# Sparse attention stage: weighted values summed on VectorE, five output products for ten, a zero group among the scores

## The chip, the core and the metric

The kernel runs on one NeuronCore of a Trainium2 chip. The metric is the device time of one execution in microseconds, median of three runs. Two layers of attention and feed-forward run as one program; the change touches the first stage, the sparse attention of layer 0, which fills roughly the first 160 us of some 807.

## What is computed

The input is 8 sequences of 256 tokens with 128 features, 16 heads of 8 features. In the first stage each token looks at itself and at the tokens 1, 2, 4, ..., 128 places back. All other keys have score 0, not minus infinity, so they all share one weight. The reference, cut to this stage:

```python
raw = jnp.einsum('blhd,bmhd->bhlm', q, k)
scores = jnp.where(mask, raw, 0.0) / scale          # mask: m == l, or m == l - 2**k
attn = jax.nn.softmax(scores, axis=-1)
out = jnp.einsum('bhlm,bmhd->blhd', attn, v).reshape(Bx, Lx, Dx)
x = layernorm(x + out @ Wo.T + bo)
```

After it come a top-2 mixture of experts with a capacity, a second attention, a third attention with a second mixture of experts, each with its normalisation.

## The kernel before

The program is written out by hand, one instruction stream per engine, with semaphores between them. In the first stage the unit of work is one sequence b (256 tokens, features on the partitions). For it:

- `project` (TensorE, lines 1234 to 1242) makes q, k and v, `evacuate` (ScalarE) copies them out of PSUM, with the sum of v over the tokens in `vsum`.
- `products` (GpSimd, line 452) multiplies q with k shifted by each of the nine offsets (`OFFSETS`, 0, 1, 2, ..., 128; NO = 9) into `prod`. Its nine instructions start when `scores` of the sequence before is done with `prod`.
- `scores` (TensorE, line 1252) sums each product over the features of a head: 9 matmuls for each of the two halves t of the tokens, into the PSUM tile `score`, 2 x 9 x 16 numbers per token row.
- `deviations` (VectorE, lines 812 to 820) takes the maximum over the nine scores, then with 0 (line 815), for the keys outside the pattern; writes minus that maximum as the tenth group of `dev` (line 817) and score minus maximum as the other nine (line 818). `exps` (ScalarE) takes the exponentials, `divide_weights` (VectorE, lines 824 to 836) the sum and the division. The tenth group (NW = 10) is the weight of every key outside the pattern.
- `turn_weights` (TensorE, lines 1262 and 1263) transposes the weights; `w_high` (ScalarE) and `w_low` (VectorE, lines 840 and 841) split them in a high and a low part.
- `cast` i (TensorE, lines 1277 and 1278, i = 0 to 4) spreads two of the ten weight groups over the features, in PSUM bank 4 or 5 in turn.
- `weigh` (VectorE, lines 854 and 856) multiplies them with v shifted by the offset, or, for the tenth, with `vsum`, into `yt[:, o, :]`.
- `output` i (TensorE, line 1286) multiplies two of the ten slices of `yt` with Wo and adds all of them up in one PSUM tile; `residual` (VectorE, line 872) adds bias and x. Then come two transposes (line 1301), `moments` and `scale_rows` of the normalisation, `turn_rows` (line 1310) and the `router` (line 1320).

The helper `pipelined` sets the order: each engine has a list of steps with an offset, and in pass j runs the step for sequence j + offset. So in one pass TensorE works on the scores of sequence j+2, the casts and outputs of j+1, and the normalisation and router of j. Every engine works its list strictly in order, and a wait at its head holds all that is behind. Before, the lists of VectorE and TensorE are:

```python
pipelined(dve, [(bind(weigh, (0, 1)), 1), (normalise, 0), (deviations, 2), (bind(weigh, (2,)), 1),
                (divide_weights, 2), (bind(weigh, (3, 4)), 1), (w_low, 2), (logits, 0), (residual, 1)])
pipelined(pe, [(bind(cast, 0), 1), (bind(cast, 1), 1), (bind(scores, 0), 2), (turn_sum, 0), (shared_early, 0),
               (project, 3), (bind(scores, 1), 2), (bind(output, 0), 1), (bind(cast, 2), 1), ...
```

`early_low_weights` (GpSimd, line 436) runs two large subtractions near the end of the stage, for the experts that follow.

Of the kernel before, what the change touches and what calls it, by code (L numbers as in the profile page):

```python
# [12 lines left out]
ALU = mybir.AluOpType  # L13
# [3 lines left out]
P = 128  # L17
# [17 lines left out]
NW = NO + 1  # L35
# [152 lines left out]
def build(nc, d_x, d_wa, d_w1, d_w2, d_cols, d_rows, d_b2, d_wl, d_watt, d_wkv, d_w3, d_w4, d_const, const_at, d_out):  # L188
    with ExitStack() as ctx:
# [132 lines left out]
        def sems(names):  # L322
# [10 lines left out]
        (max_raw, max_ready, dev_ready, den_part, den_ready, rden_ready, wn_ready, wlo_ready, y_ready,  # L333
         z_ready, stat_ready, mv_ready, var_ready, xn_ready, logit_ready) = sems(
            "max_raw max_ready dev_ready den_part den_ready rden_ready wn_ready wlo_ready y_ready "
# [38 lines left out]
        score = ps_score[:, 0:TILES * NO * H].rearrange("p (t o h) -> p t o h", t=TILES, o=NO)  # L374
# [423 lines left out]
        def _(dve):  # L798
            dve.memset(yt[:, :, :], 0.0).then_inc(setup, 1)
            dve.wait_ge(loaded, 7 * 16)  # L800
# [8 lines left out]
            def deviations(b):  # L809
                sv = score.rearrange("p t o h -> p t h o")  # L810
                dve.wait_ge(score_ready, b + 1)
                dve.tensor_reduce(rowmax[:, :, :], sv, AX.X, ALU.max).then_inc(max_raw, 1)
                dve.wait_ge(max_raw, b + 1)

                dve.tensor_scalar(rowmax[:, :, :], rowmax[:, :, :], 0.0, None, ALU.max).then_inc(max_ready, 1)
                dve.wait_ge(max_ready, b + 1)
                dve.tensor_scalar(dev[:, :, NO, :], rowmax[:, :, :], -1.0, None, ALU.mult)
                dve.tensor_tensor(dev[:, :, 0:NO, :], score,
                                  rowmax[:, :, None, :].to_broadcast([P, TILES, NO, H]),
                                  ALU.subtract).then_inc(dev_ready, 1)  # L820
# [23 lines left out]
            def weigh(b, pairs):  # L844
# [3 lines left out]
                for i in pairs:  # L848
                    dve.wait_ge(cast_ready, 5 * b + i + 1)
                    for o in (2 * i, 2 * i + 1):  # L850
                        w = ps_cast[i % 2][:, (o % 2) * L:(o % 2 + 1) * L]
                        if o < NO:
                            s = OFFSETS[o]
                            last = dve.tensor_tensor(yt[:, o, s:], w[:, s:], vt[:, bass.ds(b * L, L - s)], ALU.mult)  # L854
                        else:
                            last = dve.tensor_scalar(yt[:, o, :], w, vsum[:, bass.ds(b, 1)], None, ALU.mult)
                    last.then_inc(y_ready, 1)

# [69 lines left out]
            pipelined(dve, [(bind(weigh, (0, 1)), 1), (normalise, 0), (deviations, 2), (bind(weigh, (2,)), 1),  # L928
# [862 lines left out]
```

## Time and profile before

| what | value |
|---|---|
| median of 3 runs | 815.48 us (813.72 to 818.52) |
| the profiled execution | 808.75 us, of which the span of the trace is 806.6 us |
| TensorE busy in the span | 691.6 us (86%) |
| VectorE busy | 505.3 us (63%) |
| ScalarE, GpSimd busy | 375.2 us (47%), 242.1 us (30%) |
| mean granted clock of TensorE | 0.959 of full speed |

A busy share is an average over stages with different limits, so what counts for this change is read from the first stage: which instruction ends which wait there. The names PE, DVE, ACT and POOL are TensorE, VectorE, ScalarE and GpSimd, PEld is TensorE's weight load; an fp32 matmul of the program shows as two records of each. A row of the timeline merges neighbours of one kind: its second number is then the time from the start of the first to the end of the last.

### The profile page before, as it was taken

The numbers are of one execution on the slowest core, as the hardware profiler recorded it, in microseconds if no ns is written. First come the engines' busy times: TensorE is split into PE (matmuls) and PEld (weight loads), VectorE is DVE, ScalarE is ACT, GpSimd is POOL, SyncE is SP. The second block draws the span as 40 slices with busy tenths as digits, with TensorE's granted clock in tenths as the row PEclk, the third lists the DMA queues.
The fourth block names the chain that finished last, engine by engine and source line by source line (L and its number), as shares of the span: only waits on it lengthen the run. The fifth ranks groups of instructions, "written<-read, shape, count | busy, mean of one in ns | idle before, by whom it ended". The sixth has DMA issues, their size and how long they took to land.

```text
span 806.6 us, 14717 instructions
## 1 busy us (share of the span) xinstructions
PE 691.6 (86%) x5225; PEld 508.7 (63%) x5225; DVE 505.3 (63%) x1150; ACT 375.2 (47%) x606; POOL 242.1 (30%) x383
## 2 busy tenths in 40 slices
PE   2699999979799997578988978999898997989995
PEld 1688888756487775355655545556555654767773
DVE  1346777677478887566777362455454645779886
ACT  1112211354476774166767733443435435657662
POOL 6324533622000000345655421333423334100001
PEclk9999999999899999599999996999999998999998
DMA  8600000000000001400000000000000000000000
GB/s 277 245 1 2 0 0 1 1 1 1 1 0 1 1 0 37 173 1 2 2 0 0 1 1 2 2 1 2 0 0 0 0 2 2 0 1 13 7 14 20
DMA packets 6223, 16.41 MB, mean 20 GB/s; under 512 B 1360, under 2 KB 4256, under 8 KB 5024
## 3 DMA queue, kind: packets, MB, share of 16 engines
q1 hardware_dynamic: 4736, 7.98, 2.9%
q0 software_dynamic: 1440, 7.80, 2.7%
q8 instruction: 30, 0.49, 0.2%
q14 instruction: 17, 0.14, 0.1%
HBM read 14.80 MB, written 1.05 MB: 20 GB/s over the span
## 4 chain that ended last, share of the span: by engine, by line
issue 36%; PE 33%; DVE 19%; ACT 6%; POOL 4%; DMA 0%; DVEq 0%; POOLq 0%; ACTq 0%; SPq 0%
PE psum L1252 4%; PE psum L1559 3%; ACT probs L688 3%; PE psum L1286 2%; PE psum L1653 2%; DVE head_max L1163 2%; PE psum L1656 2%; DVE reach L991 2%; POOL probs L530 2%; PE psum L1539 1%; POOL rstd L463 1%; DVE sum_inv L1139 1%; PE psum L1520 1%; DVE head_max L1162 1%; PE psum L1487 1%
## 5 line engine op out<-in xcount | busy, mean ns | idle before, releaser
L463 POOL TENSOR_TENSOR rstd<-var,half 128x2 f32<-128x2 f32 (+1 forms) x40 | 30.5, 763 | 330.6 <-DVE var L898 292.3
L530 POOL TENSOR_SCALAR_AFFINE_SELECT probs<-probs 128x512 f32<-128x512 f32 x128 | 82.4, 667 | 88.1 <-ACT probs L688 88.0
L688 ACT ACTIVATE probs<-psum 128x768 f32<-128x768 f32 x128 | 97.6, 812 | 14.6 <-PE psum L1544 12.5
L1046 DVE TENSOR_TENSOR h_gated<-h_act,psum 128x1024 f32<-128x1024 f32 x64 | 78.0, 1219 | 29.5 <-ACT h_act L652 20.4
L700 ACT ACTIVATE packs<-psum 128x512 fp32r<-128x512 f32 x64 | 37.4, 601 | 88.6 <-PE psum L1521 88.5
L1053 DVE TENSOR_TENSOR h_lo<-h_gated,h_hi 128x1024 fp32r<-128x1024 f32 x64 | 78.0, 1219 | 1.0 <-ACT h_hi L661 0.9
L661 ACT ACTIVATE h_hi<-h_gated 128x1024 fp32r<-128x1024 f32 x64 | 68.0, 1063 | 20.8 <-PE psum L1433 17.6
L1162 DVE TENSOR_REDUCE head_max<-psum 128x2 f32<-128x256 f32 x64 | 26.9, 421 | 64.8 <-PE psum L1656 64.7
L452 POOL TENSOR_TENSOR prod<-qt,kt 128x256 f32<-128x256 f32 (+8 forms) x72 | 47.7, 696 | 34.9 <-PE psum L1252 28.2
L1431 PE MATMUL psum<-h_hi,down_hi 128*128 128x512 f32 x128 | 51.7, 404 | 4.7 <-DVE h_lo L1053 4.7
L1414 PE MATMUL psum<-x_hi,up_hi 128*128 128x512 f32 x128 | 50.8, 397 | 0.0
L1416 PE MATMUL psum<-x_hi,up_lo 128*128 128x512 f32 x128 | 50.8, 397 | 0.0
L1432 PE MATMUL psum<-h_lo,down_hi 128*128 128x512 f32 x128 | 50.4, 393 | 0.0
L1433 PE MATMUL psum<-h_hi,down_lo 128*128 128x512 f32 x128 | 50.3, 393 | 0.0
L1252 PEld LDWEIGHTS psum<-head_sum,prod 128*128 128x128 f32 x288 | 41.6, 227 | 9.3 <-POOL prod L452 8.7
L1252 PE MATMUL psum<-head_sum,prod 128*128 128x16 f32 x288 | 40.7, 286 | 8.0 <-POOL prod L452 8.0
L1286 PE MATMUL psum<-yt,wa 128*128 128x256 f32 x160 | 46.2, 415 | 0.5 <-DVE yt L854 0.5
L652 ACT ACTIVATE h_act<-psum,cols 128x512 f32<-128x512 f32 x64 | 40.5, 688 | 12.6 <-PE psum L1416 12.6
L1163 DVE TENSOR_REDUCE head_max<-psum 128x2 f32<-128x512 f32 x64 | 43.6, 682 | 0.0
L1539 PE MATMUL psum<-packs 32*128 32x128 f32 (+1 forms) x512 | 39.0, 303 | 4.1 <-DVE head_max L1163 1.8
L1520 PE MATMUL psum<-qk_hi,rep 128*128 128x256 f32 x128 | 38.6, 327 | 3.8 <-DVE qk_lo L1132 2.8
L789 ACT ACTIVATE h_act<-psum 128x1024 f32<-128x1024 f32 x32 | 32.8, 1026 | 16.6 <-PE psum L1416 16.1
(268 smaller groups left out, 1576.9 us busy)
## 6 DMA issues: line engine op xcount, KB each, us to landing
rep<-d_const POOLq DMA_DIRECT2D x1, 2048.0 KB, 8.3
up_hi<-d_w POOLq DMA_DIRECT2D x2, 1024.0 KB, 7.4
down_hi<-d_w POOLq DMA_DIRECT2D x2, 1024.0 KB, 9.3
w_up<-d_w SPq DMA_DIRECT2D x1, 1280.0 KB, 9.5
w_down<-d_w SPq DMA_DIRECT2D x1, 1280.0 KB, 11.1
w_up<-d_w SPq DMA_DIRECT2D x1, 1024.0 KB, 4.7
w_down<-d_w SPq DMA_DIRECT2D x1, 1024.0 KB, 6.9
d_out<-xn SPq DMA_DIRECT2D x8, 128.0 KB, 1.8
```

The lines of the kernel that those rows point to most:

```text
L530: last = pool.affine_select(out=blocks, in_=blocks, compare_op=ALU.is_ge, fill=0.0, base=0, pattern=[[0, 4], [1, P]], channel_multiplier=-1)
L661: act.activation(h_hi[:, u % 2, :, :], h_gated[:, u % 2, :, :], ACT.Copy).then_inc(h_hi_ready, 1)
L688: act.activation(probs[:, r % 2, 2 * pair:2 * pair + 2, :], psum[:, 2 + 2 * pair:4 + 2 * pair, 0:3 * P], ACT.Exp, scale=(LINE_SCALE, SCALE ...
L1046: dve.tensor_tensor(h_gated[:, u % 2, :, :], h_act[:, u % 2, :, :], bank[2 + u % 2][:, None, :].to_broadcast([P, HC, W]), ALU.mult).then_i ...
L1053: dve.tensor_tensor(h_lo[:, u % 2, :, :], h_gated[:, u % 2, :, :], h_hi[:, u % 2, :, :].bitcast(F32), ALU.subtract).then_inc(h_lo_ready, 1)
L1163: dve.tensor_reduce(m[:, 1], s2[:, :, P:3 * P], AX.X, ALU.max).then_inc(max_read, 1)
L1252: last = pe.matmul(score[:, t, o, :], prod[:, o, t * P:(t + 1) * P], head_sum[:, :], start=True, stop=True)
L1286: last = pe.matmul(ps_o[:, 0:L], wa[:, 3, :], yt[:, o, :], start=(o == 0), stop=(o == NW - 1))
L1414: pe.matmul(out, w, hi, start=True, stop=False)
L1416: last = pe.matmul(out, w_rest, hi, start=False, stop=True)
L1431: pe.matmul(ps_o, w, h_hi[:, u % 2, c, :], start=(layer == 1 and u == 0 and c == 0), stop=False)
L1432: pe.matmul(ps_o, w, h_lo[:, u % 2, c, :], start=False, stop=False)
```

## The change

Four things change, all in the first stage.

1. `score` has ten groups, the tenth set to zero once at the start (`zero_score`). `deviations` then reduces over ten groups and subtracts over ten, and the two instructions on lines 815 and 817 are gone.
2. After the nine products with v, one VectorE instruction adds slices 4 to 7 of `yt` onto slices 0 to 3 (128 x 1024), and the last weight group is not multiplied alone but multiplied and added to slice 8 in one instruction, into slice 9. Both are in the new step `weigh_rest`, which stands in the list where `weigh` (3, 4) stood, ahead of `w_low`.
3. TensorE multiplies five slices with Wo, not ten: the four sums and slice 9. The five `output` steps, which stood between the casts, become one at the end of the pass, behind the router.
4. `residual` of sequence j stands at the head of pass j, where it was at the end of pass j-1. Instructions come in the same order; only the place of the loop's end moves.

```diff
-        score = ps_score[:, 0:TILES * NO * H].rearrange("p (t o h) -> p t o h", t=TILES, o=NO)
+        score = ps_score[:, 0:TILES * NW * H].rearrange("p (t o h) -> p t o h", t=TILES, o=NW)
...
             dve.memset(yt[:, :, :], 0.0).then_inc(setup, 1)
+            dve.memset(score[:, :, NO, :], 0.0).then_inc(zero_score, 1)
...
+                dve.wait_ge(zero_score, 1)
                 dve.wait_ge(score_ready, b + 1)
-                dve.tensor_reduce(rowmax[:, :, :], sv, AX.X, ALU.max).then_inc(max_raw, 1)
-                dve.wait_ge(max_raw, b + 1)
-                dve.tensor_scalar(rowmax[:, :, :], rowmax[:, :, :], 0.0, None, ALU.max).then_inc(max_ready, 1)
+                dve.tensor_reduce(rowmax[:, :, :], sv, AX.X, ALU.max).then_inc(max_ready, 1)
                 dve.wait_ge(max_ready, b + 1)
-                dve.tensor_scalar(dev[:, :, NO, :], rowmax[:, :, :], -1.0, None, ALU.mult)
-                dve.tensor_tensor(dev[:, :, 0:NO, :], score,
-                                  rowmax[:, :, None, :].to_broadcast([P, TILES, NO, H]),
+                dve.tensor_tensor(dev[:, :, :, :], score,
+                                  rowmax[:, :, None, :].to_broadcast([P, TILES, NW, H]),
                                   ALU.subtract).then_inc(dev_ready, 1)
...
+            def weigh_rest(b):
+                weigh(b, (3,))
+                s = OFFSETS[8]
+                far, rest = (ps_cast[0][:, side * L:(side + 1) * L] for side in range(2))
+                dve.wait_ge(cast_ready, 5 * b + 5)
+                dve.tensor_tensor(yt[:, 8, s:], far[:, s:], vt[:, bass.ds(b * L, L - s)], ALU.mult).then_inc(y_far, 1)
+                dve.wait_ge(y_ready, 5 * b + 4)
+                dve.tensor_tensor(yt[:, 0:4, :], yt[:, 0:4, :], yt[:, 4:8, :], ALU.add).then_inc(y_summed, 1)
+                dve.wait_ge(y_far, b + 1)
+                dve.scalar_tensor_tensor(yt[:, 9, :], rest, vsum[:, bass.ds(b, 1)], yt[:, 8, :],
+                                         ALU.mult, ALU.add).then_inc(y_ready, 1)
...
-            pipelined(dve, [(bind(weigh, (0, 1)), 1), (normalise, 0), (deviations, 2), (bind(weigh, (2,)), 1),
-                            (divide_weights, 2), (bind(weigh, (3, 4)), 1), (w_low, 2), (logits, 0), (residual, 1)])
+            pipelined(dve, [(residual, 0), (bind(weigh, (0, 1)), 1), (normalise, 0), (deviations, 2), (bind(weigh, (2,)), 1),
+                            (divide_weights, 2), (weigh_rest, 1), (w_low, 2), (logits, 0)])
...
-            def output(b, i):
-                if i == 0:
-                    pe.wait_ge(z_ready, b)
-                pe.wait_ge(y_ready, 5 * b + i + 1)
-                for o in (2 * i, 2 * i + 1):
-                    last = pe.matmul(ps_o[:, 0:L], wa[:, 3, :], yt[:, o, :], start=(o == 0), stop=(o == NW - 1))
-                if o == NW - 1:
-                    last.then_inc(o_ready, 1)
+            def output(b):
+                pe.wait_ge(z_ready, b)
+                pe.wait_ge(y_summed, b + 1)
+                for o in range(4):
+                    pe.matmul(ps_o[:, 0:L], wa[:, 3, :], yt[:, o, :], start=(o == 0), stop=False)
+                pe.wait_ge(y_ready, 5 * b + 5)
+                pe.matmul(ps_o[:, 0:L], wa[:, 3, :], yt[:, 9, :], start=False, stop=True).then_inc(o_ready, 1)
...
-                           (project, 3), (bind(scores, 1), 2), (bind(output, 0), 1), (bind(cast, 2), 1),
-                           (bind(output, 1), 1), (bind(cast, 3), 1), (turn_rows, 0), (bind(output, 2), 1),
-                           (bind(cast, 4), 1), (turn_weights, 2), (bind(output, 3), 1), (router, 0),
-                           (bind(output, 4), 1)])
+                           (project, 3), (bind(scores, 1), 2), (bind(cast, 2), 1), (bind(cast, 3), 1), (turn_rows, 0),
+                           (bind(cast, 4), 1), (turn_weights, 2), (router, 0), (output, 1)])
```

The first place is the end of a pass on TensorE, from the transposes of the weights on (ew are the weights, yt the weighted values, wa the weights Wo). Line numbers of the changed kernel differ; names say what is what. Before:

```order
L1262 MATMUL psum<-ident,ew 128x128 [waits wlo_ready,wn_ready]
L1263 MATMUL psum<-ident,ew 32x128
L1262 MATMUL psum<-ident,ew 128x128
L1263 MATMUL psum<-ident,ew 32x128
L1286 MATMUL psum<-yt,wa 128x256 [waits y_ready]
L1286 MATMUL psum<-yt,wa 128x256
L1320 MATMUL psum<-proj_w,xcur 128x8 [waits v_out,xcur_ready]
L1320 MATMUL psum<-proj_w,xcur 128x8
L1286 MATMUL psum<-yt,wa 128x256 [waits y_ready]
L1286 MATMUL psum<-yt,wa 128x256
```

The same place of the changed kernel, again up to the end of the pass:

```order
L1272 MATMUL psum<-ident,ew 128x128 [waits wlo_ready,wn_ready]
L1273 MATMUL psum<-ident,ew 32x128
L1272 MATMUL psum<-ident,ew 128x128
L1273 MATMUL psum<-ident,ew 32x128
L1329 MATMUL psum<-proj_w,xcur 128x8 [waits v_out,xcur_ready]
L1329 MATMUL psum<-proj_w,xcur 128x8
L1295 MATMUL psum<-yt,wa 128x256 [waits y_summed,z_ready]
L1295 MATMUL psum<-yt,wa 128x256 x3
L1297 MATMUL psum<-yt,wa 128x256 [waits y_ready]
```

All five output products now stand behind the router and wait for the sum; the pairs that stood ahead of casts 2, 3 and 4 and around the router are gone.

The second place is VectorE from the division of the weights (line 834) to the end of the pass. Before:

```order
L834 TENSOR_TENSOR ew<-ew,rden 128x320 [waits rden_ready]
L854 TENSOR_TENSOR yt<-psum,ht 128x224 [waits cast_ready]
L854 TENSOR_TENSOR yt<-psum,ht 128x192
L854 TENSOR_TENSOR yt<-psum,ht 128x128 [waits cast_ready]
L856 TENSOR_SCALAR yt<-psum,vsum 128x256
L840 TENSOR_TENSOR w_lo<-psum,w_hi 128x256 [waits whi_ready]
L841 TENSOR_TENSOR w_lo<-psum,w_hi 32x256
L861 TENSOR_TENSOR zr<-psum,rows 128x16 [waits router_ready]
```

The changed kernel:

```order
L834 TENSOR_TENSOR ew<-ew,rden 128x320 [waits rden_ready]
L853 TENSOR_TENSOR yt<-psum,ht 128x224 [waits cast_ready]
L853 TENSOR_TENSOR yt<-psum,ht 128x192
L861 TENSOR_TENSOR yt<-psum,ht 128x128 [waits cast_ready]
L863 TENSOR_TENSOR yt<-yt 128x1024 [waits y_ready]
L865 SCALAR_TENSOR_TENSOR yt<-psum,vsum,yt 128x256 [waits y_far]
L840 TENSOR_TENSOR w_lo<-psum,w_hi 128x256 [waits whi_ready]
L841 TENSOR_TENSOR w_lo<-psum,w_hi 32x256
L870 TENSOR_TENSOR zr<-psum,rows 128x16 [waits router_ready]
```

The 128x1024 sum comes in ahead of the last weighted slice and of the low parts of the weights.

## Rows read from the trace of the kernel before

**Rows 1.** The page: the span, and a group: busy us, mean ns, idle before.
```profile
span 806.6 us, 14717 instructions
...
L1053 DVE TENSOR_TENSOR h_lo<-h_gated,h_hi 128x1024 fp32r<-128x1024 f32 x64 | 78.0, 1219 | 1.0 <-ACT h_hi L661 0.9
```

**Rows 2.** Timeline of PE, one pass: start us, us, engine, line, operation, idle before.
```profile
93.87 1.11 PE L1286 MATMUL psum<-yt,wa 128*128 128x256 f32 x4
94.63 0.47 PE L1277 MATMUL psum<-w_hi,sel_off 128*128 128x256 f32 x1
...
99.35 0.33 PE L1262 MATMUL psum<-ident,ew 128*128 128x128 f32 x1 [0.81 <-DVE ew L834]
...
101.24 1.11 PE L1286 MATMUL psum<-yt,wa 128*128 128x256 f32 x4
102.00 0.47 PE L1277 MATMUL psum<-w_hi,sel_off 128*128 128x256 f32 x1
```

**Rows 3.** Timeline of DVE, the same pass, and the start of the next one.
```profile
94.06 0.46 DVE L812 TENSOR_REDUCE rowmax<-psum 128x32 f32<-128x288 f32 x1 [0.62 <-PE psum L1252]
94.56 0.31 DVE L815 TENSOR_SCALAR rowmax<-rowmax 128x32 f32<-128x32 f32 x1
94.90 0.66 DVE L817 TENSOR_SCALAR dev<-rowmax 128x32 f32<-128x32 f32 x1
95.47 0.44 DVE L818 TENSOR_TENSOR dev<-psum,rowmax 128x288 f32<-128x288 f32 x1
...
98.73 0.57 DVE L834 TENSOR_TENSOR ew<-ew,rden 128x320 f32<-128x320 f32 x1
99.22 0.84 DVE L854 TENSOR_TENSOR yt<-psum,ht 128x224 f32<-128x224 f32 x3
...
101.14 0.40 DVE L841 TENSOR_TENSOR w_lo<-psum,w_hi 32x256 fp32r<-32x256 f32 x1
...
108.73 0.46 DVE L812 TENSOR_REDUCE rowmax<-psum 128x32 f32<-128x288 f32 x1 [0.62 <-PE psum L1252]
```

**Rows 4.** Lines 829 and 817 in all eight passes: duration in ns, min/median/max.
```profile
L829 DVE TENSOR_TENSOR ew<-ew x8: 452/990/996, 32.2 to 141.1; 128x288 f32<-128x288 f32 x8
L817 DVE TENSOR_SCALAR dev<-rowmax x8: 181/654/657, 29.7 to 138.1; 128x32 f32<-128x32 f32 x8
```

**Rows 5.** Timeline of POOL: the nine products of the same pass.
```profile
94.11 6.05 POOL L452 TENSOR_TENSOR prod<-qt,kt 128x256 f32<-128x256 f32 x9 [1.43 <-PE psum L1252]
```

**Rows 6.** Timeline of PE: first output products, cast 2 behind them, cast 0 of the next.
```profile
48.66 2.05 PE L1286 MATMUL psum<-yt,wa 128*128 128x256 f32 x4
50.16 0.78 PE L1277 MATMUL psum<-w_hi,sel_off 128*128 128x256 f32 x1
...
58.01 0.39 PE L1277 MATMUL psum<-w_hi,sel_off 128*128 128x256 f32 x1
```

**Rows 7.** Stretches of PE: length, busy (records), granted clock, DMA share, GB/s.
```profile
79.00:93.75 14.75, 13.93 (x97) 1.00 0.00 0
132.50:136.25 3.75, 3.75 (x38) 1.00 0.00 0
136.50:139.75 3.25, 3.25 (x12) 0.50 0.00 0
208.25:210.00 1.75, 0.00 (x0) 1.00 0.00 0
210.00:211.50 1.50, 1.45 (x6) 1.00 0.00 0
212.00:214.75 2.75, 2.75 (x8) 0.50 0.00 0
...
345.00:360.00 15.00, 11.15 (x102) 1.00 0.00 1
```

**Rows 8.** Timeline of POOL and DVE at the end of the stage.
```profile
153.87 4.51 POOL L436 TENSOR_TENSOR down_lo<-w_down,down_hi 128x2048 fp32r<-128x2048 f32 x1
...
156.97 1.44 DVE L898 TENSOR_SCALAR var<-mv 128x2 f32<-128x2 f32 x1
```

More of the change, by code:

```diff
@@ L332, in build @@
         prod_ready, rstd_ready = sems("prod_ready rstd_ready")
-        (max_raw, max_ready, dev_ready, den_part, den_ready, rden_ready, wn_ready, wlo_ready, y_ready,
+        zero_score, y_summed, y_far = sems("zero_score y_summed y_far")
+        (max_ready, dev_ready, den_part, den_ready, rden_ready, wn_ready, wlo_ready, y_ready,
          z_ready, stat_ready, mv_ready, var_ready, xn_ready, logit_ready) = sems(
-            "max_raw max_ready dev_ready den_part den_ready rden_ready wn_ready wlo_ready y_ready "
+            "max_ready dev_ready den_part den_ready rden_ready wn_ready wlo_ready y_ready "
             "z_ready stat_ready mv_ready var_ready xn_ready logit_ready")
@@ L851, in weigh @@
                         w = ps_cast[i % 2][:, (o % 2) * L:(o % 2 + 1) * L]
[L852 to L856, printed above, removed]
-                    last.then_inc(y_ready, 1)
+                        s = OFFSETS[o]
+                        last = dve.tensor_tensor(yt[:, o, s:], w[:, s:], vt[:, bass.ds(b * L, L - s)], ALU.mult)
+                    last.then_inc(y_ready, 1)
+            def weigh_rest(b):
[9 more added lines that the diff above has]
+                                         ALU.mult, ALU.add).then_inc(y_ready, 1)
             def logits(b):
@@ L1249, in scores @@
                         pe.wait_ge(setup, 3)
+                        pe.wait_ge(zero_score, 1)
                     pe.wait_ge(dev_ready, b)
```

## The prediction

> **What bounds the kernel now.** The span is 806.6 us [rows 1]; the profiled execution took 808.75, 2.15 more, and lies 6.7 under the median of the three runs, 815.48. I add the sum below to both and take the median's as the prediction, since nothing in the profile says where the 6.7 us went.
>
> I first read the stretches of TensorE, then its timeline for one pass, then VectorE's for the same pass. TensorE is busy 13.93 of 14.75 us of a pass [rows 7], and one pass follows the other every 14.67 us (94.06 to 108.73 for the same instruction, line 812) [rows 3]. So TensorE looks like the bound, and the change takes work from it. But there is one idle stretch that repeats, 0.81 us ahead of the transposes of the weights (line 1262), and VectorE's line 834 ends it [rows 2]. That is the other chain: scores done, maximum (812), deviations (818), exponentials, division (834), transposes, w_high, w_low, casts, next scores. It is only a little shorter than TensorE's own list. What the change does to it decides.
>
> I count from the start of line 812, 94.06, as 0. Line 834 ends at 5.24 (98.73 + 0.57), the transposes start at 5.29, cast 0 of the next sequence at 7.94 (102.00) [rows 2, 3]. From there to the next line 812 it is 6.73 us of casts, scores, projections and scores again, which the change doesn't touch.
>
> **Part 1, the zero group.** Lines 815 and 817 go: 0.34 us (94.56 to 94.90) and 0.57 (94.90 to 95.47) of the chain [rows 3], 0.91 together. The reduction and the subtraction grow from 288 to 320 elements, some 0.03 us each. Lines 817 and 829 take 0.18 and 0.45 us in the one pass in which GpSimd makes no products, but 0.65 and 0.99 in the others [rows 4]. The addition is about the same 0.5 us for 32 elements and for 288: it is a wait for GpSimd's product under way (nine in 6.05 us [rows 5]), not a slower rate. Line 829 will again wait for the end of one, so I take a saving of 0.8 us: line 834 ends at 4.45 instead of 5.24. With no wait left it would be 3.9, with the full wait 4.5.
>
> **Part 2, the sum on VectorE.** Three products with v follow line 834 and end 0.76 us behind it (99.22 + 0.84 against 99.30) [rows 3]: 5.2. Then comes the sum of 128 x 1024 elements from SBUF. Line 1053 has that shape and takes 1.22 us while GpSimd is mostly idle [rows 1]. Here GpSimd is in its last two products, which end near 6. By the fixed wait of part 1 the sum takes 1.22 plus 0 to 0.54 us; I take 0.3: it ends at 6.7. If instead two SBUF operands beside GpSimd always ran at the ratio of line 829 (0.99 to 0.45), it would take 2.7 us and end at 7.9.
>
> The Trainium skill, "SBUF — State Buffer", section "Who interferes with whom", says that a VectorE instruction with two inputs in SBUF and a GpSimd instruction that reads SBUF exclude each other for a whole instruction. By that rule the addition is at most one product, as the first reading has it; by a shared rate the pass would be 1.2 us longer than in my sum. The equal additions in [rows 4] agree with the rule.
>
> The last slice (0.48 for 0.47, multiply and add for multiply) and w_low come behind the sum now and are done at about 7.8 (before: 101.14 + 0.40, that is 7.48 [rows 3]). They are hidden by the output products, which end later.
>
> **Part 3, five products.** Two products with Wo take 0.76 us (101.24 to 102.00) [rows 2], so five go for 1.9 us of TensorE's time a pass. But those that stay have moved. Before, six of the ten filled the time in which TensorE would else have waited for line 834, and the last four filled that of w_high and w_low. Now TensorE has casts 2 and 3 done at about 1.0, then only the transposes of the normalisation and cast 4 before line 834 ends at 4.45, then transposes and router (to about 5.6), and waits for the sum until 6.75. Only then come the five products, 6.75 + 1.9 = 8.65, and behind them, in the same queue, cast 0 and all else. It was 7.94. So a pass is **0.7 us longer** at the same clock, 15.4 for 14.67. Bounds: line 829 and the sum without any wait, 7.6 (0.3 shorter); the sum at 2.7 us, 9.9 (1.9 longer). `residual` comes 0.7 later too, and its transposes stand behind the scores, over 2 us later: no cost. GpSimd's products end near 7, ahead of the scores at 9.7.
>
> **Part 4, TensorE's clock.** This is the largest term. The stretch from 1.0 to 6.75 has under 2 us of work in it, in pieces. Rows on what the clock does: at 136.4 it fell to the lower level, 1.2 GHz, after nearly 4 us of nothing but 16-column matmuls and two transposes, though the engine counts as busy all through, and at 211.5 after 1.75 us of nothing and 1.45 of full work; each time it stayed low for at least 2.75 to 3.25 us [rows 7]. Against it: from 345 to 360 the engine was busy 11.15 of 15 us and the clock held, and so it did in all passes up to 132 with their 0.8 us of idle time [rows 7]. The new stretch is longer and emptier than both that made it fall. I take a fall in each pass. It ends after the products and casts have begun; these run at half speed (1.50 us for two products at 48.66, against 0.76 [rows 2, 6]). A low stretch of 3.3 us filled with dense work costs 1.7 us, and where the fall comes early and the rise waits for the dense work, up to 3. I take 2.2 a pass.
>
> **The sum.** First pass with output products: the first weights come 0.9 us earlier (part 1); the products wait until about 55.2, run at half speed (5 x 0.75) and end at 58.9, where cast 0 began at 58.01 at full speed [rows 6]; the casts behind them are then slow as well, unless the clock comes up: +1.5 (0.5 to 2.4). Five full passes (line 812 at 64.66 to 123.40): 5 x 0.7 = 3.5, and 5 x 2.2 = 11 for the clock. The last scores (137.36) have no GpSimd work beside them, the sum starts near 4.6 there and the list is even by itself, with part of a clock fall that the kernel before has there too: +1.4. At the end of the stage, the sum of the last sequence meets GpSimd's two subtractions of 4.5 us each, which read SBUF: it has to wait for the end of the first (153.87 before), delays the second, and with it line 898 (1.44 us for two numbers a row, it ends as that subtraction does [rows 8]), by the sum's length: +1.2. Together 1.5 + 3.5 + 11 + 1.4 + 1.2 = **18.6 us**. On the profiled execution 808.75 this gives 827.4; on the median 815.48 it gives **834**.
>
> **The rivals.**
> The clock holds (A). For it: 345 to 360, 74% busy, at full clock. Against it: the fall at 136.4, with no idle time at all. Then 0.5 + 3.5 - 0.3 + 1.2 = +4.9: 820.
> The clock stays low (B). In its first 50 us the kernel ran at half speed through long busy stretches [rows 6]. If the clock doesn't come up in the 6 us of products and casts, a pass costs some 8 us more than now instead of 2.9. Three or four passes of this give +35 to +45: 855.
> TensorE is the bound after all (C, faster). If the sum were done by the time TensorE has finished cast 4, router and transposes, the pass would lose the full 1.9 us and some switching between kinds of matmul, 0.2: 7 x 2.1 = -15, 801. The point at which it turns is the start of the output products: at 6.04 (7.94 - 1.9) a pass is even, later it is longer. For it: the busy share of TensorE. Against it: line 834 would have to end at 3.75 or the sum take 0.6 us, half of what line 1053 takes.
> No effect (D): the waits of lines 829 and the sum both happen to vanish, the clock holds, and the pass is 0.3 us shorter: within 2 us of now.
>
> **How the numbers follow.** My forecast 0.70 (its own range 825 to 842: the clock's term from 3 to 18 us), A 0.14, B 0.06, C 0.05, D 0.05. A change of 0.5%, 4.1 us, is about what a measurement of this kernel can tell from none. Faster: C and a little of D, 0.06. Same: most of D and a good third of A, 0.10. Slower: 0.84. The range of 8 in 10 takes in the forecast and the upper part of A, and leaves out B, C and D: 818 to 845.
>
> **What would show it.** In the changed profile, the output products would wait for the 128x1024 sum in each pass, some 1.1 us after the router; that sum would take 1.2 to 1.8 us; line 812 would come every 17 to 18 us, or every 15.4 where the granted clock holds 1.00; the granted clock would show 0.50 for some 3.3 us or more in most passes, beginning while TensorE waits. TensorE's busy share of a pass, at full clock, would fall under 80%. I am wrong if the sum ends before 6 us of the pass, if line 834 ends over 1.2 us earlier than now, or if the clock holds at 1.00 over the whole stage.

## The result, and the profile after

The changed kernel takes 831.58 us (median of 4 runs, 831.07 to 831.86). The kernel before, run beside it on the same chip, takes 814.6 (4 runs, 811.1 to 818.52). The ratio is 1.0206, with a 95% interval of 1.0158 to 1.0255: slower by 13 to 21 us. The forecast was 834, range 818 to 845.

The page of the changed kernel, its span:

```profile
span 830.1 us, 14558 instructions
```

The span is 23.5 us longer than the profiled one of before [rows 1], more than the medians say. The experiments come back to that.

TensorE's timeline for one pass of the changed kernel (it answers to [rows 2]; the pass starts with line 816 at 84.73):

```profile
86.44 0.38 PE L1287 MATMUL psum<-w_hi,sel_off 32*128 32x256 f32 x1 [0.48 <-DVE yt L853]
...
89.40 0.48 PE L1272 MATMUL psum<-ident,ew 128*128 128x128 f32 x1 [2.24 <-DVE ew L834]
...
90.31 0.86 PE L1329 MATMUL psum<-proj_w,xcur 128*128 128x8 f32 x4
91.64 3.69 PE L1295 MATMUL psum<-yt,wa 128*128 128x256 f32 x8 [0.47 <-DVE yt L863]
95.17 0.60 PE L1297 MATMUL psum<-yt,wa 128*128 128x256 f32 x2
95.42 0.47 PE L1287 MATMUL psum<-w_hi,sel_off 128*128 128x256 f32 x1
```

The idle time ahead of the weights' transposes was 0.81 us before; now there are 0.48, 2.24 and 0.47. Four output products take over 3.5 us (91.64 to 95.17), where two took 0.76 before. Cast 0 of the next sequence (95.42) begins 10.69 us after line 816. Before it was 7.94.

VectorE's timeline for the same pass (answers to [rows 3]):

```profile
84.73 0.49 DVE L816 TENSOR_REDUCE rowmax<-psum 128x32 f32<-128x320 f32 x1 [0.62 <-PE psum L1262]
85.26 0.49 DVE L818 TENSOR_TENSOR dev<-psum,rowmax 128x320 f32<-128x320 f32 x1
...
88.75 0.60 DVE L834 TENSOR_TENSOR ew<-ew,rden 128x320 f32<-128x320 f32 x1
...
90.03 1.47 DVE L863 TENSOR_TENSOR yt<-yt 128x1024 f32<-128x1024 f32 x1
...
95.92 0.48 DVE L881 SCALAR_TENSOR_TENSOR zt<-psum,cols,xt 128x256 f32<-128x256 f32 x1 [3.29 <-PE psum L1297]
...
102.13 0.49 DVE L816 TENSOR_REDUCE rowmax<-psum 128x32 f32<-128x320 f32 x1 [0.62 <-PE psum L1262]
```

Line 834 ends 4.62 us into the pass (5.24 before). The sum ends at 6.77 and the low weights (line 841, 92.15 + 0.40) at 7.82. The pass takes 17.40 us.

Stretches of TensorE in that pass: length, busy (records), granted clock, DMA share, GB/s (answer to [rows 7]):

```profile
84.75:88.00 3.25, 1.94 (x14) 1.00 0.00 0
88.50:95.00 6.50, 5.13 (x16) 0.50 0.00 0
95.50:101.75 6.25, 6.25 (x53) 1.00 0.00 0
...
84.75:102.15 17.40, 14.22 (x86) 0.80 0.00 0
```

The clock falls to 1.2 GHz inside the 2.24 us in which TensorE waits for line 834, and it is back at about 95.2, when the fifth output product starts. The transposes, the router and the first four output products run at half speed. The fifth (95.17, with cast 0 at 95.42 behind it) and the casts and scores that follow don't. The records show such a fall in each of the five passes behind the first one with output products.

The end of the stage: GpSimd's two subtractions, the last sum on VectorE and the last output products (answers to [rows 8]):

```profile
167.05 4.52 POOL L437 TENSOR_TENSOR up_lo<-w_up,up_hi 128x2048 fp32r<-128x2048 f32 x1
171.52 5.49 POOL L437 TENSOR_TENSOR down_lo<-w_down,down_hi 128x2048 fp32r<-128x2048 f32 x1
```

```profile
169.52 3.13 DVE L863 TENSOR_TENSOR yt<-yt 128x1024 f32<-128x1024 f32 x1
...
177.34 0.48 DVE L881 SCALAR_TENSOR_TENSOR zt<-psum,cols,xt 128x256 f32<-128x256 f32 x1 [4.21 <-PE psum L1297]
```

```profile
172.79 3.75 PE L1295 MATMUL psum<-yt,wa 128*128 128x256 f32 x8 [2.98 <-DVE yt L863]
176.34 0.96 PE L1297 MATMUL psum<-yt,wa 128*128 128x256 f32 x2
```

The sum takes 3.13 us here. It ends at 172.65, which is 1.08 us behind the end of the first subtraction (171.57), about as long as it takes by itself (1.22 at 157.19); and the second subtraction takes 5.49 us for 4.51 before. Both fit a sum that waits for the first subtraction and then holds up the second. The products then run at the lower clock once more.

The table shows where the 23.5 us between the two profiled executions lie. The gate's start is the first line on `g_c`, the first thing behind the stage on VectorE, 163.82 before and 186.09 after.

| stretch | before | after | more | forecast |
|---|---|---|---|---|
| start to the second line 812/816 | 48.86 | 48.51 | -0.35 | 0 |
| first pass with output products | 15.80 | 18.46 | +2.66 | +1.5 |
| the next five passes | 72.70 | 85.96 | +13.26 | +14.5 |
| last scores to the gate | 26.46 | 33.16 | +6.70 | +2.6 |
| gate to the end of the span | 642.8 | 644.0 | +1.2 | 0 |

### The profile page after: what moved, and what is told of

It is laid out like the page before. It is cut to its first block, busy times and chain, and to the rows that moved or that the text cites. A ratio compares the mean times of both kernels' runs of the same rounds, so it can differ in the third digit from the quotient of the medians.

```text
span 830.1 us, 14558 instructions
## 1 busy us (share of the span) xinstructions
PE 693.3 (84%) x5145; PEld 511.0 (62%) x5145; DVE 511.8 (62%) x1143; ACT 374.4 (45%) x606; POOL 249.3 (30%) x383
## 4 chain that ended last, share of the span: by engine, by line
issue 36%; PE 32%; DVE 20%; ACT 6%; POOL 4%; DVEq 0%; DMA 0%; POOLq 0%; ACTq 0%; SPq 0%
PE psum L1262 4%; PE psum L1295 3%; PE psum L1566 3%; ACT probs L689 2%; PE psum L1660 2%; DVE head_max L1172 2%; PE psum L1663 2%; POOL probs L531 2%; DVE reach L1000 1%; DVE yt L863 1%; PE psum L1527 1%; PE psum L1546 1%; POOL rstd L464 1%; DVE sum_inv L1148 1%; DVE head_max L1171 1%
## 5 line engine op out<-in xcount | busy, mean ns | idle before, releaser
L453 POOL TENSOR_TENSOR prod<-qt,kt 128x256 f32<-128x256 f32 (+8 forms) x72 | 53.8, 783 | 34.4 <-PE psum L1262 27.5
L653 ACT ACTIVATE h_act<-psum,cols 128x512 f32<-128x512 f32 x64 | 40.6, 689 | 12.6 <-PE psum L1423 12.6
L790 ACT ACTIVATE h_act<-psum 128x1024 f32<-128x1024 f32 x32 | 32.8, 1026 | 17.8 <-PE psum L1423 17.3
L1546 PEld LDWEIGHTS psum<-packs 32*128 32x128 f32 x512 | 27.8, 186 | 20.1 <-issue 11.3
```

Source lines behind the costliest of these rows:

```text
L453: last = pool.tensor_tensor(prod[:, i, off:], qt[:, off:], kt[:, 0:L - off], ALU.mult)
L1546: last = pe.matmul(bank[2 + g][:, c0:c0 + L - t0], k[:, (c0 // L) * P:(c0 // L + 1) * P], q[:, t0:], start=(t0 == 0), stop=not att, skip_g ...
```

## The experiments

Each kernel was measured beside the kernel before, whose medians were 813.84 (12 runs), 813.35 (16) and 813.84 (20). The ratios are given with their 95% intervals; they compare the runs as a whole and are not the quotients of two medians.

**Is it the clock?** Products on fixed data, their result unused, in the empty stretch.

```diff
+            def fill(count):
+                for _ in range(count):
+                    pe.matmul(bank[6][:, L:], wa[:, 3, :], wa[:, 0:2, :].rearrange("p a b -> p (a b)"), start=True, stop=True)
...
-                           (bind(cast, 4), 1), (turn_weights, 2), (router, 0), (output, 1)])
+                           (bind(cast, 4), 1), (fill_long, 2), (turn_weights, 2), (router, 0), (fill_short, 1), (output, 1)])
```

`fill_long` is five products, `fill_short` two.

> The changed kernel with work that keeps TensorE busy and is of no use: five 256-column fp32 products between cast 4 and the transposes of the weights, two between the router and the output products, written to an unused half of a PSUM bank. They fit in the stretches in which TensorE waits for line 834 (2.2 us) and for the sum. Theory 1 (each pass is 0.7 us longer by the order and 2 us by TensorE's clock falling while it waits): the granted clock holds at 1.00 through the stage, a pass takes 15.4 to 15.6 us instead of 17.2 to 17.8, and the kernel takes 816 to 820 us. Rival (the clock falls cost nothing, since the time is set by VectorE's chain): a pass stays at 17.2 us or grows, 831 to 834 us.

Measured: 827.62 us (820.78 to 831.86), ratio 1.0143 (1.006 to 1.0225). The total missed, and the clock held in every second pass only. Behind the first one the passes came in two kinds, 15.69 and 15.71 us or 18.36 and 18.37, and a last one of 14.97. (The last of the five passes is shorter in the kernel before too, 13.96 us for 14.67.) The windows of two neighbours:

```profile
80.50:98.75 18.25, 17.77 (x99) 0.81 0.00 0
64.75:80.50 15.75, 14.93 (x99) 1.00 0.00 1
```

With the clock at full speed a pass takes 15.7 us. Where it fell, it fell ahead of the fillers (cast 4 at 82.24 ran at half speed already), and they ran at half speed and delayed the weights' transposes as well. That is dearer than the fall alone.

**Fillers a little earlier**: one ahead of cast 4, four behind it, one behind the router (`fill(n)` makes a step of n products here).

```diff
-                           (project, 3), (bind(scores, 1), 2), (bind(cast, 2), 1), (bind(cast, 3), 1), (turn_rows, 0),
-                           (bind(cast, 4), 1), (turn_weights, 2), (router, 0), (output, 1)])
+                           (project, 3), (bind(scores, 1), 2), (bind(cast, 2), 1), (bind(cast, 3), 1), (turn_rows, 0), (fill(1), 1),
+                           (bind(cast, 4), 1), (fill(4), 2), (turn_weights, 2), (router, 0), (fill(1), 1), (output, 1)])
```

> The changed kernel with six idle-time products in place of seven, spread otherwise: one between the transposes of the normalisation and cast 4, four behind cast 4, one behind the router. In the first filled kernel the clock held in two passes, which took 15.7 us, and fell in the others, which took 17.7 to 18.4, each time ahead of the filling work. Theory 1 (clock): with the gap ahead of cast 4 filled too, the clock holds in most passes, each of those takes 15.4 to 15.6 us, and the kernel 815 to 820 us. Rival (the length of a pass has nothing to do with the clock): passes with the clock held are as long as those without.

Measured: 825.85 us (824.49 to 827.84), ratio 1.017 (1.0139 to 1.0202). Now the clock holds in all five passes: four take 15.68 or 15.69 us, the last 14.98. One of them on TensorE, then its window:

```profile
94.63 1.99 PE L1300 MATMUL psum<-wa 128*128 128x256 f32 x8
96.93 0.33 PE L1272 MATMUL psum<-ident,ew 128*128 128x128 f32 x1 [0.31 <-DVE ew L834]
...
99.17 1.97 PE L1295 MATMUL psum<-yt,wa 128*128 128x256 f32 x8 [0.70 <-DVE yt L863]
100.97 0.59 PE L1297 MATMUL psum<-yt,wa 128*128 128x256 f32 x2
101.22 0.47 PE L1287 MATMUL psum<-w_hi,sel_off 128*128 128x256 f32 x1
```

```profile
92.25:108.00 15.75, 14.68 (x98) 1.00 0.00 0
```

The output products start 6.92 us into the pass (line 816 at 92.25), as in the changed kernel (6.91). They take 2.05 us instead of 3.78, and cast 0 comes at 8.97 instead of 10.69. So the change's own order costs 1.0 us a pass, and the clock 1.7 more. The gate starts at 171.60 instead of 186.09, 14.5 us earlier. Of this 8.2 us lie in the five passes and 2.7 in the first one. Another 3.4 lie ahead of it, where profiles of one code differ too (47.3 to 48.9 us for that of the kernel before). The total shows only part of the 14.5: the time behind the gate was 651.1 us instead of 644.0.

**Is it the sum?** The sum is cut to one column of each slice, so that four of the weighted slices are missing in the output:

```diff
-                dve.tensor_tensor(yt[:, 0:4, :], yt[:, 0:4, :], yt[:, 4:8, :], ALU.add).then_inc(y_summed, 1)
+                dve.tensor_tensor(yt[:, 0:4, 0:1], yt[:, 0:4, 0:1], yt[:, 4:8, 0:1], ALU.add).then_inc(y_summed, 1)
```

> The changed kernel with the 128x1024 sum cut to one column of each slice: the sum is left out, and so four of the weight groups are missing in the output. All waits and the place of the five products stay. Theory 1: the products start right behind the router, 1.1 us earlier in a pass; TensorE still has the empty stretch up to line 834, so the clock still falls; a pass takes 16.0 to 16.3 us, the kernel 822 to 826. Rival (the sum alone makes the change slow): with it gone the five saved products count, a pass takes 13.5 to 14 us, and the kernel under 812.

Measured: 832.16 us (824.9 to 833.73), ratio 1.0188 (1.0112 to 1.0263), the same total as with the sum. Both expectations missed. But the stage itself was shorter in the profile: the gate starts at 179.56, 6.5 us earlier than with the sum, and the time behind it was 651.2 us for 644.0. A pass took 16.9 to 17.0 us. TensorE's timeline and the stretches of one, with line 816 at 98.87:

```profile
103.54 0.47 PE L1272 MATMUL psum<-ident,ew 128*128 128x128 f32 x1 [2.24 <-DVE ew L834]
...
105.16 3.76 PE L1295 MATMUL psum<-yt,wa 128*128 128x256 f32 x8
...
109.17 0.47 PE L1287 MATMUL psum<-w_hi,sel_off 128*128 128x256 f32 x1
```

```profile
98.75:102.00 3.25, 2.08 (x15) 1.00 0.00 0
102.50:109.00 6.50, 5.46 (x17) 0.50 0.00 0
109.50:115.75 6.25, 6.25 (x54) 1.00 0.00 0
```

TensorE no longer waits for VectorE ahead of the products. The fall is still there, since the 2.24 us behind cast 4 are, and the products run at half speed as before. Of 0.62 us by which they start earlier (6.29 for 6.91), cast 0 gets 0.39.

The same kernel with the fillers of the previous one:

> The kernel without the sum (four weight groups missing in the output), with the six filling products. Without filling it took 832 us, as long as with the sum, with the clock low for 7 us in each pass. Theory 1: the sum's 1.47 us were hidden in that low stretch; with the clock held a pass takes 14.2 to 14.5 us, 1.0 to 1.2 less than with the sum, and the kernel 808 to 812. Rival (the sum costs nothing at any clock): the same time as with sum and filling.

Measured: 821.22 us (818.83 to 827.86), ratio 1.0127 (1.0079 to 1.0175). The total missed, with 651.8 us behind the gate, and the passes are 14.72 to 14.76 us. In the one that starts at 90.79, the filler behind the router, the output products, and the window:

```profile
96.32 0.68 PE L1300 MATMUL psum<-wa 128*128 128x256 f32 x2
96.83 1.89 PE L1295 MATMUL psum<-yt,wa 128*128 128x256 f32 x8
```

```profile
90.75:105.50 14.75, 14.41 (x98) 1.00 0.00 0
```

The four kernels make a square of pass lengths:

| pass, us | clock falls | clock holds |
|---|---|---|
| with the sum | 17.2 to 17.8 | 15.69 |
| sum of one column | 16.9 to 17.0 | 14.74 |

At full clock the sum costs 0.95 us a pass, and without it the new order is even with the 14.67 of before. Both are bounds: in the kernel of 14.74 the filler ends at 96.83, while the cut sum was done at 96.50, so without the filler the products could have started some 0.3 us earlier. The clock costs 1.5 to 2.1 us with the sum and some 2.2 without. The two overlap: together they make the pass 2.4 to 3.0 us longer than 14.74, not 3.2. In the column of the falls the passes with the sum also get shorter one by one (17.76, 17.40, 17.24, 17.17) and near the length of those without it; why isn't shown. Nor does a run move all output products to the end of the pass without cutting their number, so that what the late place costs by itself is not measured.

**The zero group alone**, added to the kernel before:

```diff
-                dve.tensor_scalar(rowmax[:, :, :], rowmax[:, :, :], 0.0, None, ALU.max).then_inc(max_ready, 1)
...
-                dve.tensor_scalar(dev[:, :, NO, :], rowmax[:, :, :], -1.0, None, ALU.mult)
-                dve.tensor_tensor(dev[:, :, 0:NO, :], score,
-                                  rowmax[:, :, None, :].to_broadcast([P, TILES, NO, H]),
+                dve.tensor_tensor(dev[:, :, :, :], score,
+                                  rowmax[:, :, None, :].to_broadcast([P, TILES, NW, H]),
```

> The kernel before with the zero group alone: maximum and subtraction over ten groups, lines 815 and 817 gone, ten output products in their old places, no sum. Theory 1 (VectorE's chain to line 834 ended TensorE's one wait of a pass): the chain is 0.8 us shorter, the wait of 0.8 us goes, a pass takes 14.0 instead of 14.67 us, and the kernel 808 to 811 us against 814.6. Rival (TensorE's own list is the bound and the wait would move): 814 to 815.

Measured: 808.73 us (804.91 to 811.64, 9 runs), ratio 0.9937 (0.9898 to 0.9975). The total is as expected, but not for the expected reason. The passes in the profile are still 14.67 us. VectorE in one:

```profile
93.70 0.49 DVE L815 TENSOR_REDUCE rowmax<-psum 128x32 f32<-128x320 f32 x1 [0.62 <-PE psum L1252]
...
95.13 0.73 DVE L853 TENSOR_TENSOR yt<-psum,ht 128x248 f32<-128x248 f32 x2 [0.41 <-PE psum L1278]
...
96.47 0.69 DVE L826 SCALAR_TENSOR_TENSOR den<-ew,den 128x32 f32<-128x32 f32 x1
...
98.38 0.56 DVE L833 TENSOR_TENSOR ew<-ew,rden 128x320 f32<-128x320 f32 x1
```

Two instructions are gone, and in their place VectorE waits 0.41 us for cast 2, which stands behind two output products on TensorE. The rest of the saving goes into line 826, which takes 0.69 us; in the kernel before it is line 827:

```profile
97.23 0.29 DVE L827 SCALAR_TENSOR_TENSOR den<-ew,den 128x32 f32<-128x32 f32 x1
```

Line 833 ends 5.24 us into the pass, as before. In which other part the 5 us of the median were gained, this profiled execution (811.64) doesn't show.

**The zero group, and cast 2 ahead of output 0.**

```diff
-                           (project, 3), (bind(scores, 1), 2), (bind(output, 0), 1), (bind(cast, 2), 1),
+                           (project, 3), (bind(scores, 1), 2), (bind(cast, 2), 1), (bind(output, 0), 1),
```

> The kernel before with the zero group, and cast 2 ahead of output 0 on TensorE. With the zero group alone a pass stayed at 14.67 us, though two instructions of VectorE's chain were gone: VectorE waited 0.4 us for cast 2, which stands behind output 0, and its line 834 ended as late as ever. Theory 1 (that wait took up the saving): line 834 ends at 4.6 instead of 5.2 us of a pass, a pass takes 14.0 to 14.2 us, and the kernel 804 to 806 us against 808.7 with the zero group alone. Rival (TensorE's list is the bound): 14.67, and no change from 808.7.

Measured: **802.97 us** (800.74 to 811.86, 6 runs), ratio 0.9899 (0.9856 to 0.9943): 0.6 to 1.4% faster than the kernel before, and so faster than the changed one as well. The wait for cast 2 is gone:

```profile
89.18 0.49 DVE L815 TENSOR_REDUCE rowmax<-psum 128x32 f32<-128x320 f32 x1 [0.62 <-PE psum L1252]
...
90.11 0.72 DVE L853 TENSOR_TENSOR yt<-psum,ht 128x248 f32<-128x248 f32 x2
...
93.20 0.61 DVE L833 TENSOR_TENSOR ew<-ew,rden 128x320 f32<-128x320 f32 x1
...
103.24 0.49 DVE L815 TENSOR_REDUCE rowmax<-psum 128x32 f32<-128x320 f32 x1 [0.62 <-PE psum L1252]
```

Line 833 ends at 4.63, 0.61 us earlier, and the pass is 14.06 us, 0.61 shorter. All ten output products are still there and the clock holds.

**The sum and the five products without the zero group**: the lines of `deviations` as before, all else as in the changed kernel.

> The changed kernel without the zero group: the maximum with 0 and the negation are back on VectorE (two instructions, 0.8 us of chain), the sum and the five late products stay. Theory 1: sum and order cost, the zero group gives 0.8 us a pass back, so this one is slower than the changed kernel by 4 to 7 us: 835 to 839. Rival (the zero group gives nothing once TensorE waits for the sum): 831 to 832.

Measured: 844.13 us (835.41 to 846.29), ratio 1.0324 (1.0244 to 1.0404). It is slower than the changed kernel, as expected, but by more: 12.6 us by the medians. The passes take 17.6 to 19.1 us. A window of one pass:

```profile
85.75:104.75 19.00, 15.40 (x86) 0.73 0.00 0
```

With the chain longer again the low stretches grow as well, some to 10 to 14 us. In the profiles 6.5 us of the difference lie in the stage (the gate starts at 192.61), as expected, and 7.9 behind it (651.9 us for 644.0, see below).

**A smaller sum, early.** The zero group, casts 2 and 3 first, slices 0 and 1 plus slices 2 and 3 (128 x 512) right behind the first products with v, eight output products, four of them between the casts again, and the router ahead of the weights' transposes:

```diff
+            def weigh_first(b):
+                weigh(b, (0, 1))
+                dve.wait_ge(y_ready, 5 * b + 2)
+                dve.tensor_tensor(yt[:, 0:2, :], yt[:, 0:2, :], yt[:, 2:4, :], ALU.add).then_inc(y_summed, 1)
...
+                           (output_pair, 1), (turn_rows, 0), (bind(output, 2), 1),
+                           (bind(cast, 4), 1), (router, 0), (turn_weights, 2), (bind(output, 3), 1),
+                           (bind(output, 4), 1)])
```

> A version meant to keep what is good: zero group, casts 2 and 3 ahead of the output products, slices 0 and 1 of the weighted values with slices 2 and 3 added to them (128x512) in VectorE's idle time behind the first weigh, so eight products in place of ten, and the router ahead of the transposes of the weights, in TensorE's wait. Theory 1: cast 0 of the next sequence starts at 6.9 instead of 7.9 us, a pass takes 13.5 to 13.8 us, the clock holds as in the kernel before, 801 to 806 us. Rival (with less work on TensorE the clock falls in each pass here too): 815 or more.

Measured: 805.76 us (802.37 to 814.3, 12 runs), ratio 0.9917 (0.9887 to 0.9947). The clock holds in the passes and they take 13.60 to 13.64 us, the shortest of all. But from the last line 815 to the gate it is 29.6 us, for 26.5 in the kernel with cast 2 first. In the stretch around 140.97 TensorE waits 1.31 us for VectorE, the clock falls (141.75 to 148.75), and eight records of four products take 3.55 us:

```profile
140.97 0.44 PE L1321 MATMUL psum<-ident,xn 128*128 128x128 f32 x2 [1.31 <-DVE xn L920]
...
145.45 3.55 PE L1297 MATMUL psum<-yt,wa 128*128 128x256 f32 x8
```

The same kernel with three fillers, once, in the pass of the last but one sequence:

```diff
+            def fill_last(b):
+                if isinstance(b, int) and b == B - 2:
+                    for _ in range(3):
+                        pe.matmul(bank[6][:, L:], wa[:, 3, :], wa[:, 0:2, :].rearrange("p a b -> p (a b)"), start=True, stop=True)
...
-                           (output_pair, 1), (turn_rows, 0), (bind(output, 2), 1),
+                           (fill_last, 0), (output_pair, 1), (turn_rows, 0), (bind(output, 2), 1),
```

> The kernel of the run before with the sum of two pairs, casts 2 and 3 ahead of the outputs and eight output products, plus three filler products (on fixed data, result unused) once, in the pass of the last but one sequence, ahead of its first output pair. In that kernel the profile showed TensorE idle for 1.31 us ahead of the transposes at 140.97, the granted clock low from 141.75 to 148.75, and 29.6 us from the last line 815 (128.17) to the first line on g_c (157.79), against 26.5 in the kernel with cast 2 ahead of output 0. Theory: the empty stretch makes the clock fall, and the fillers hold it: that distance becomes 26.5 to 27 us, the passes stay at 13.6, and the median comes 2 to 3 us below the 805.8 of the kernel without fillers, near 803. Rival: the clock falls all the same or the distance has another cause; then it stays at 29.6 or grows by the fillers' 1.1 us, and the time is 806 to 807.

Measured: 803.98 us (801.44 to 807.55), ratio 0.9893 (0.9845 to 0.9941). The distance to the gate is 27.5 us, and the clock is at full speed from 135.5 to the gate:

```profile
145.02 0.44 PE L1326 MATMUL psum<-ident,xn 128*128 128x128 f32 x2 [0.32 <-DVE xn L920]
145.65 1.13 PE L1302 MATMUL psum<-yt,wa 128*128 128x256 f32 x4 [0.20 <-DVE yt L853]
```

So with three products that nobody needs the distance was 2.2 us shorter in this profile; the pass ahead of it was 0.5 us longer (13.41 for 12.90), with another fall of the clock at its end (128.7 to 135.5). The medians of the three kernels near 804 can't be told apart: their intervals overlap.

**Does the time behind the stage have a fixed length?** There are needless operations on VectorE, ahead of the gate of the kernel before, five or ten of them:

```diff
+            for _ in range(5):
+                link(dve.tensor_scalar(g["rest"][:, :, :], c[:, :, :], 1.0, None, ALU.mult))
             link(dve.tensor_scalar(c[:, :, :], c[:, :, :], 1.0, None, ALU.add))
```

> The kernel before with five needless VectorE operations on 128x128 (0.33 us each with their waits, 1.6 us in all) ahead of the first line on g_c behind the stage. Nothing else differs, and all of the added work is on the one chain that runs there. In the profiled runs so far the time from that line to the end, with the same code, was 642.8 us (kernel before) to 651.7, and it went with the time that the records show at the lower clock there, 65 us to 92. Theory: this part has no fixed length; which of its stretches run at the lower clock depends on when it starts. Then the time from that line on is not 642.8 + 1.6 = 644.4 but anything up to 653, and the low time differs from 65 us by over 5. Rival: the part has a fixed length, and the differences came from the added fillers themselves; then it is 644.4 within 0.5, low time 65 within 3, and the median is 1.6 above the kernel before.

> The same with ten such operations, 3.3 us. Theory (no fixed length): 646.1 us plus or minus up to 7 from the first line on g_c, with a low time other than 65 us, and not simply twice the difference of the run with five. Rival (fixed length): 646.1 within 0.5, and the median 3.3 above the kernel before.

Measured: 813.34 us (ratio 1.0023, 0.9996 to 1.005) and 817.27 us (1.005, 1.0029 to 1.007), 10 runs each. The operations took 1.3 and 2.6 us (161.12 to 162.42, 160.82 to 163.43). Windows of TensorE from the gate to the end of the span, of the kernel before, the changed one, the one with early fillers and that with five operations, one fence each:

```profile
163.82:806.60 642.78, 556.68 (x4450) 0.95 0.03 9
```

```profile
186.09:830.10 644.01, 557.32 (x4450) 0.95 0.03 9
```

```profile
171.60:822.70 651.10, 567.00 (x4450) 0.93 0.03 9
```

```profile
161.12:810.30 649.18, 561.08 (x4450) 0.94 0.03 9
```

Less the added operations the last one is 647.9 us, and its sister with ten is 648.4. Both are over 5 us more than in the kernel before, with the same code. Over all thirteen profiles the length goes with the mean clock: 642.8 to 644.0 us at 0.95 (four), 644.2 to 648.4 at 0.94 (five), 651.1 to 651.9 at 0.93 (four). So it has no fixed length in a single execution. That its length depends on when it starts is not shown: one profile of each kernel can't tell this from a change between executions. Over ten runs the ratios stand for +1.9 us (-0.3 to +4.1) and +4.1 us (+2.4 to +5.7), and the medians moved by -0.5 and +3.4. The intervals contain the 1.3 and 2.6 us that were added, so over ten runs nothing beyond the added work is seen. What decides between the lengths stays open.

## Why the prediction was right, and where it wasn't

**The bound.** It held that the chain of the weights decides, not TensorE's 94% of busy time. Taking 1.9 us of products from TensorE made the pass longer, and taking 0.6 us from the chain, TensorE's work unchanged, made it 0.61 shorter.

**Part 1, the zero group.** Mis-sized: 0.8 us forecast, 0.62 measured. Line 834 ends at 4.62, past the 4.5 that the forecast gave for the full wait. Line 829 took 1.01 us, so its wait behind GpSimd stayed in full, as in that bound; what the bound left out is line 827, which took 0.46 us for 0.29. The forecast also missed a condition. On the kernel before, the saving is swallowed by the wait for cast 2 (0.41 us) and by that same line, 0.69 us there; here it came through because output 0 had moved from ahead of cast 2.

**Part 2, the sum.** 1.52 us forecast, 1.47 in each pass with GpSimd at work, and 6.77 for its end where 6.7 was forecast. The reading as a fixed wait is confirmed by the cut sum. Its 128 x 4 elements took 0.41 us in the passes, 0.15 in the pass without GpSimd's products, and 2.08 beside the subtraction at the end of the stage:

```profile
153.54 0.15 DVE L863 TENSOR_TENSOR yt<-yt 128x4 f32<-128x4 f32 x1
...
164.02 2.08 DVE L863 TENSOR_TENSOR yt<-yt 128x4 f32<-128x4 f32 x1
```

The products add 0.26 us to four columns and 0.25 to 1024 (1.47 for the 1.22 of line 863 at 157.19). A slower rate can't do that, nor make 2 us of four columns. The rule of the Trainium skill, "SBUF — State Buffer", section "Who interferes with whom", by which the two exclude each other for a whole instruction, agrees with this row and with the 3.13 us of the full sum (1.22 of its own). Line 817, which the prediction counted as a second witness of that rule, has only one tensor input and is none for a rule on two.

**Part 3, the order.** +0.7 forecast, +1.0 measured with the clock held (15.69 for 14.67). The step was right and the term a little small: the products start at 6.92 instead of 6.75, and take 2.05 us rather than 1.9. The turning point was right as well. Without the sum and with the clock held they start at 6.04, and the pass is 14.74. Only the lower bound of this part was added up wrong: 3.9 + 0.76 + 1.22 + 1.9 is 7.8, not 7.6, so a pass 0.2 us shorter and not 0.3.

**Part 4, the clock.** The cause was right and shown by the fillers: the fall begins while TensorE waits for line 834, in each pass. The sizes were off. The low stretch lasted not 3.3 us but 7 (88.25 to 95.25), though TensorE worked again from 89.40 on. It cost 1.5 to 2.1 us and not 2.2, because only the transposes, the router and four of the five output products lay in it: the casts, which I had counted in, ran at full speed. The products waited 0.47 us behind the router and not 1.1, since transposes and router ran at half speed ahead of them. With part 3 that is +2.65 us a pass for a forecast 2.9.

**The first pass** came out at +2.66 instead of +1.5, outside its bounds of 0.5 to 2.4. The base is loose: in two other profiles of the same code this pass of the kernel before took 14.29 and 14.28 us, not 15.80. The products (55.42 to 59.47) and most of the casts behind them, up to 60.9, ran at half speed.

**The end of the stage** was the largest miss: +6.7 us for 1.4 + 1.2. Of this the last pass with scores made 1.7 (cast 0 9.66 us after line 816, for 7.95). The last sequence made 5.0. There the sum, 3.13 us, and then all five products at half speed, 4.5 us, stand between the last product with v and the residual. Before, only the last pair did, 1.1 us. I had counted the sum's delay of GpSimd, not that TensorE has nothing else to do there and that the clock falls once more. The step by which line 898 was to come later (line 907 now) proved wrong: it took 0.17 us there, and from the residual to the gate it is 8.75 us for 8.74.

**The total.** The sum was 18.6 us; the profiled executions differ by 23.5 and the medians by 17.0. The delay runs explain the gap at least in direction: the profiled execution of before had one of the short variants of the time behind the stage (642.8 us, for 647.9 and 648.4 there). Its median is the better base, and against it the forecast is 1.6 us too high (18.6 for 17.0). That is partly luck: end and first pass were too small by 5.3 us, the five passes too large by 1.2, and the variants took back most of the rest.

**The rivals.** A (the clock holds) and B (it stays low) fell by the granted clock. A's pass, 15.4, was near what the kernel with early fillers showed, 15.69. C (TensorE is the bound) and D fell by the pass lengths.

## What to carry to other kernels

Work that can be dropped may be what fills a wait. Before taking it, ask what TensorE does in that time afterwards, and where in the queue the remaining work stands: here 1.9 us of products went and the pass grew by 2.7 us. Take from the chain first, and look which wait will come last instead: two instructions fewer were worth nothing in the passes until one cast was moved, and then 0.6 us in each. Where the profile's granted clock is the cause, products on fixed data are a cheap test of it, and profiles of single executions should be compared stage by stage, since the rest of the program can differ by as much as the effect.

## What the runs showed that was not expected

- Each fall of the clock in the passes lasted about 7 us, 88.25 to 95.25 in the pass shown, with the engine busy 5.13 of 6.5 us in it. In the kernel before the one fall in the stage lasted some 3.5.
- The same 4450 records behind the stage took 642.8 to 651.9 us, by whether their mean clock was 0.95 or 0.93. Code there was equal; the cause of the choice stays open.
- The first pass with output products took 15.80 us in the kernel before and 14.29 in the run with five added operations, whose code is the same up to there (line 812 at 47.59 and 61.88).
- A VectorE addition of 128 x 4 elements took 2.08 us beside GpSimd's subtraction of 4.52 us. It ended (164.02 + 2.08 = 166.10) just as that did (161.56 + 4.52 = 166.08).
